# I - V V' of the gating: summed by TensorE in PSUM and copied by ScalarE, in place of a subtraction on VectorE

## The chip, the cores and the metric

One core of a Trainium2 chip. The metric is the device time of one execution, in microseconds (us), from the first instruction to the last one's end as the runtime counts it. Less is better. In the rows PE is TensorE (PEld its weight loads), DVE is VectorE, ACT is ScalarE, POOL is GpSimd, SP is SyncE.

## The reference

Four sequences (b) of 512 tokens of 128 features pass one block: a layer norm with a shift and scale from a small vector c, a state-space (Mamba) layer, a gated sum, a second norm, and eight experts with top-2 gating. The gating is what the change touches:

```
xe        = einsum('ti,eir->ter', x, Vg)            # Vg: 8 x 128 x 64
proj      = einsum('ter,eir->tei', xe, Vg)
residuals = norm(x[:, None, :] - proj, axis=-1)     # = norm(x (I - V V')) for each expert
rw        = softmax(-residuals, axis=1)
mask      = (rw > 1/8) & top2(rw)
w         = rw * mask / sum(rw * mask)
out       = x Wp' + bp + sum_e w_e (x We_e' + be_e)
```

The state-space layer is the bulk of the work: for 16 states n and 256 channels d, h[t] = exp(delta[t] A[d,n]) h[t-1] + delta[t] x[t] B[t,n], and y[t] = sum over n of h[t] C[t,n].

## The kernel before

All arithmetic is in f32 but for some operands that are split into bf16 parts. A list `order`, written out by hand from the tables HEAD, SETUP, FRONT, BACK and TAIL and the lists SUM and SPREAD (`plan()`, lines 155 to 187), names pieces of work. Each of the five engines walks through the same list and issues what a piece means for it; between engines there are semaphores only. A number in SETUP, such as 1.16, places a piece behind the scan step of its whole part, sorted by its fraction.

A step s (64 of them: 4 sequences by 16 states) is: TensorE spreads a row of B over 128 partitions into the one bank Bps (`spread_B`, line 1270; for the first 6 steps from f32 rows, 16 partitions); VectorE multiplies it with dx into Dps, once per half of the channels (line 938), and scans each half, hs (line 981); ScalarE makes the decay factors dA three steps ahead (line 676); GpSimd multiplies hs with C into prod (line 559); TensorE adds prod to Yps with the identity (`nsum`, line 1267). TensorE may not write Bps for step s + 1 before both products of step s are done, so VectorE and TensorE wait for each other once a step.

HEAD is all that comes before the first scan. In it TensorE multiplies V with itself (pieces pe_V0 and pe_V1, line 1404): 8 experts, 64 rows each, into two of the three shared banks G. Behind it TensorE has Bps of step 0 (line 1277), then in the piece "first" a fill of 12 matmuls of zeros that nothing reads (`stay_busy`, line 1290), then Bps of step 1. `bank_plan` hands the banks G out in turn and makes each user wait for the release of the one before.

M, the eight matrices I - V V', is 128x8x128. VectorE makes it in the piece vec_V behind the first part of scan step 1: it subtracts each bank from the identity (line 1093), right behind the low part of the split of B (`low`, line 518) and ahead of the scan of step 2. TensorE reads M in the pieces pe_ra and pe_rb (line 1435), once per tile of 128 tokens.

V is loaded by SyncE as the ninth of its loads into a part of the tile ew, which is free until the experts' sums (`V = ew[0:RV, 0]`, line 408); the biases b9 lie in the next two parts. On ScalarE the piece act_hi (line 789, the cast of the high part of B and C to bf16) comes behind the eighth dA; VectorE's vec_rest (line 1049) needs it. GpSimd's first work behind its set-up (selB, skipD, line 547) is the piece soft_sum1 (line 493).

Of the kernel before, what the change touches and what calls it, by code (L numbers as in the profile page):

```python
# [16 lines left out]
ALU = mybir.AluOpType  # L17
# [5 lines left out]
P = 128  # L23
# [7 lines left out]
NE = 8  # L31
RV = 64
# [97 lines left out]

SETUP = {
    "act_hi": 0.06, "vec_gcol": 0.27, "vec_rest": 0.68, "act_mid": 0.69,
    "split_b0": 0.85, "split_b1": 0.86, "pe_gate0": 1.14, "vec_low": 1.15, "vec_V": 1.16, "pe_gate1": 1.83,
    "pe_z0": 2.34, "act_gate0": 2.50, "pe_z1": 2.94, "act_z0": 3.03, "act_gate1": 3.08, "split_b2": 3.11,
    "act_z1": 3.70, "split_b3": 4.30, "pool_wog": 4.45
}
# [75 lines left out]
def adaln_mamba_experts(nc, x, W_in, taps, smalls, W_x, W_out, We_Wp, be_bp, VgT, cT, wmod, eye, rows_dram, out):  # L212
    order, unmasked = plan()
    with ExitStack() as ctx:
# [9 lines left out]
        def sem(name):  # L224
# [9 lines left out]
            "c_in", "wm_in", "wm_rest_in", "ident_in", "small_in", "win_in", "wx_in", "wo_in", "v_in", "w9_in",  # L234
            "b9_in"))

        (blank_ready, one3_clear, one3_ready, reset_ready, Ae_ready, A_ready, V_done, M_ready, b9_clear, b_hi, b_rest, b_mid, b_low_rest,
         b_ready) = map(sem, (
            "blank_ready", "one3_clear", "one3_ready", "reset_ready", "Ae_ready", "A_ready", "V_done", "M_ready", "b9_clear", "b_hi", "b_rest",
            "b_mid", "b_low_rest", "b_ready"))  # L240

        (cth_ready, ch_ready, csig_ready, cs_ready, mod_done, mod_ready, gate_done,
# [19 lines left out]
        (y_ready, wout_done, x2_ready, xT2_done, h2T_ready) = map(sem, (  # L262
            "y_ready", "wout_done", "x2_ready", "xT2_done", "h2T_ready"))

        (ra_done, rb_done, sqa_some, sqa_done, sqb_some, sqb_done, lr_ready, res_ready, rmin_ready, gd_ready, ge_ready,
         lt_ready, eq_ready, eql_ready, cnt_ready, rank_ready, gs_ready, msk_ready,
         keep_ready, fw_ready, sw_ready, swz_ready, rsw_ready, w_ready) = map(sem, (
            "ra_done", "rb_done", "sqa_some", "sqa_done", "sqb_some", "sqb_done", "lr_ready", "res_ready", "rmin_ready",
            "gd_ready", "ge_ready", "lt_ready", "eq_ready", "eql_ready", "cnt_ready", "rank_ready",
            "gs_ready", "msk_ready", "keep_ready", "fw_ready", "sw_ready",  # L270
            "swz_ready", "rsw_ready", "w_ready"))

        (c_done, ew_some, ew_ready, quad_ready, pair_ready, total_ready, based_ready, gated_ready, out_ready, stored, base_done,
         base_ready, mix_ready, mix_gated, s_done, half_gated, half_ready, passing_ready, any_done, flag_ready, wout_half, x2_half, xT2_half, h2T_some, sqf_done, r2_done) = map(sem, (
            "c_done", "ew_some", "ew_ready", "quad_ready", "pair_ready", "total_ready", "based_ready", "gated_ready", "out_ready",
            "stored", "base_done", "base_ready", "mix_ready", "mix_gated", "s_done", "half_gated", "half_ready", "passing_ready",
            "any_done", "flag_ready", "wout_half", "x2_half", "xT2_half", "h2T_some", "sqf_done", "r2_done"))
        normT_done = [xT_done, xT2_done]
        xn_some = sem("xn_some")
        mean_negated = [sem(f"mean_negated{i}") for i in range(2)]  # L280


# [123 lines left out]
        ew = sb("ew", [P, NT, NE, P])  # L406
        base = sb("base", [P, T])
        V = ew[0:RV, 0]
        b9 = ew[0:NP3 * 32, 1:3].rearrange("r j e o -> r (j e o)")[:, 0:(NE + 1) * P]
        acc = sb("acc", [P, NT, P])  # L410

# [119 lines left out]
        def _(pool):  # L531
# [14 lines left out]
            for h in range(NH):  # L546
                pool.tensor_tensor(skipD[:, h], ident[:, :], Dsk[:, h:h + 1].to_broadcast([P, P]), ALU.mult
                                   ).then_inc(skip_ready, 1)

            def piece(name, q):  # L550
                if name == "scan":
# [104 lines left out]
        def _(act):  # L656
# [41 lines left out]
            def piece(name, q):  # L698
# [12 lines left out]
                elif name == "mod_rest":  # L711
                    act.wait_ge(mod_done, 2)
                    act.copy(mod[:, 2:4], Yps[:, 0, 2 * NB:4 * NB].rearrange("p (k b) -> p k b", k=2)).then_inc(mod_ready, 1)
                    act.activation(mod1[:, 2:4], Yps[:, 0, 2 * NB:4 * NB].rearrange("p (k b) -> p k b", k=2), ACT.Identity,
                                   bias=1.0).then_inc(mod_ready, 1)
                elif name in ("act_gate0", "act_gate1"):
                    i = int(name[-1])
                    act.wait_ge(gate_done, i + 1)
# [137 lines left out]
                elif name[:5] == "sq_ra":  # L856

                    j = int(name[-1])
                    k = NT * q + j
                    g = G[banks[(f"pe_ra{j}", q)][0]]  # L860
                    act.wait_ge(ra_done, k + 1)
                    for e in range(NE // 2):
                        act.activation(g[:, e * P:(e + 1) * P], g[:, e * P:(e + 1) * P], ACT.Square,  # L863
                                       accum_out=r2[:, q, j, e:e + 1]
                                       ).then_inc(sqa_some if e < NE // 2 - 1 else sqa_done, 1)
                elif name[:5] == "sq_rb" and q < NB - 1:
                    j = int(name[-1])
                    k = NT * q + j
                    g = G[banks[(f"pe_rb{j}", q)][0]]
                    act.wait_ge(rb_done, k + 1)  # L870
                    for e in range(NE // 2):
                        act.activation(g[:, e * P:(e + 1) * P], g[:, e * P:(e + 1) * P], ACT.Square,  # L872
                                       accum_out=r2[:, q, j, NE // 2 + e:NE // 2 + e + 1]
                                       ).then_inc(sqb_some if e < NE // 2 - 1 else sqb_done, 1)
                elif name == "act_sqrt":
                    if q < NB - 1:
                        act.wait_ge(sqa_done, NT * (q + 1))
                        act.wait_ge(sqb_done, NT * (q + 1))
                    else:
                        act.wait_ge(r2_done, 2 * NT)  # L880
                    if q > 0:
                        act.wait_ge(res_ready, q)
                    act.activation(lr[:, :, :], r2[:, q], ACT.Ln, bias=tiny).then_inc(lr_ready, 1)
                    act.wait_ge(lr_ready, q + 1)
                    if q > 0:
                        act.wait_ge(rmin_ready, q)
                        act.wait_ge(ge_ready, NT * q)
                    act.activation(res[:, :, :], lr[:, :, :], ACT.Exp, scale=0.5).then_inc(res_ready, 1)
                elif name == "act_gexp":
                    if q > 0:  # L890
                        act.wait_ge(keep_ready, q)
                    if q < NB - 1:
                        act.wait_ge(rmin_ready, q + 1)
                        for j in range(NT):
                            act.activation(ge[:, j], res[:, j], ACT.Exp, scale=-1.0, bias=rmin[:, j:j + 1]).then_inc(ge_ready, 1)
                    else:
                        act.wait_ge(gd_ready, 1)
                        act.activation(ge[:, :, :], gd[:, :, :], ACT.Exp).then_inc(ge_ready, NT)
                elif name[:5] == "act_c":
                    j, i = int(name[5]), int(name[6])  # L900
                    act.wait_ge(c_done, NE * q + 2 * j + i + 1)
                    act.wait_ge(w_ready, q + 1)
                    if turn(q) > 0:
                        act.wait_ge(total_ready, min(turn(q), NB - 1) if q <= NB else turn(q))
                    if q == NB:
                        act.wait_ge(s_done, 2)
                    c = expert_bank(q, j, i)
                    for e in range(4):
                        act.activation(ew[:, j, 4 * i + e], c[:, e * P:(e + 1) * P], ACT.Identity,  # L909
                                       scale=w[:, j, 4 * i + e:4 * i + e + 1]).then_inc(ew_some if e < 3 else ew_ready, 1)  # L910
                elif name == "act_base":
                    act.wait_ge(base_done, q + 1)
                    if q > 0:
                        act.wait_ge(based_ready, q)
                    else:
                        act.wait_ge(gates_ready, 2)
                    cols = T if q < NB - 1 else 2 * P
                    act.copy(base[:, 0:cols], G[g[0]][:, 0:cols]).then_inc(base_ready, 1)
# [11 lines left out]
        def _(vec):  # L930
# [27 lines left out]
            def piece(name, q):  # L958
# [127 lines left out]
                                             ).then_inc(delta_ready, 1)  # L1086
                elif name == "delta_x0" and q == 0:
                    delta_x(vec, q, int(name[-1]))
                elif name == "vec_V":
                    for i in range(2):  # L1090
                        b = banks[(f"pe_V{i}", 0)][0]
                        vec.wait_ge(V_done, i + 1)
                        vec.tensor_tensor(M[:, 4 * i:4 * i + 4], ident[:, :].unsqueeze(1).to_broadcast([P, 4, P]),
                                          G[b][:, :].rearrange("p (e i) -> p e i", e=4), ALU.subtract
                                          ).then_inc(M_ready, 1)
                elif name in ("vec_y0", "vec_y1"):

                    h = int(name[-1])
# [145 lines left out]
        def _(pe):  # L1244
# [50 lines left out]
            def piece(name, q):  # L1295
# [103 lines left out]
                elif name in ("pe_V0", "pe_V1"):  # L1399
                    i = int(name[-1])  # L1400
                    g = shared(name, q)
                    pe.wait_ge(v_in, 16)
                    for e in range(4):
                        mm = pe.matmul(g[:, e * P:(e + 1) * P], V[:, 4 * i + e], V[:, 4 * i + e], start=True, stop=True)
                    mm.then_inc(V_done, 1)
                elif name == "pe_wout":
                    g = shared(name, q)
# [128 lines left out]
```

## Time and profile before

| what | us |
|---|---|
| median of 3 runs | 318.6 (317.61 to 320.3) |
| the profiled execution's own time | 318.71 |
| its span, first to last instruction | 316.9 |
| V V' on TensorE | 20.66 to 22.71 |
| the fill of 12 matmuls | 23.82 to 28.09 |
| the two subtractions of M on VectorE | 37.34 to 38.61 |

The profile is one execution. A start and a duration in its rows count from the span's start. An engine's instructions overlap a little, so start to start is what one holds its engine for, and the duration is a bit longer. The granted clock (PEclk) is TensorE's: 1.00 is 2.4 GHz, 0.50 is 1.2 GHz.

### The profile page before, as it was taken

To read this page: it belongs to the slowest core of one execution; us is meant where nothing else is said; L and a number is where in the kernel's file an instruction comes from. 1 tells how busy PE (TensorE), PEld (TensorE's weight loads), DVE (VectorE), ACT (ScalarE), POOL (GpSimd) and SP (SyncE) were. 2 spreads that over 40 slices of the span, in tenths; PEclk is the share of its full clock that TensorE was granted. 3 is DMA by queue.
4 is the path that set the end of the run, shared out by engine and by line. 5 is a ranking of instruction groups with operands and counts; after the bars stand their busy time and mean duration, and the time that the engine had idled before them with its cause. 6 is when DMAs were issued, how large, how long until landed. Compare 5 with 4: busy or idle time off the path is not lost.

```text
span 316.9 us, 4155 instructions
## 1 busy us (share of the span) xinstructions
PE 292.5 (92%) x864; PEld 136.6 (43%) x864; DVE 285.8 (90%) x456; ACT 237.9 (75%) x616; POOL 246.5 (78%) x176
## 2 busy tenths in 40 slices
PE   4997999999998999999998989999899999996994
PEld 4552444344434443344453424344434345443454
DVE  3569999999999999999999998999999999946792
ACT  2277769999989998878798999974966975542641
POOL 4005998999999999975999999995699997399000
PEclk9997699999999999999999989999999999999999
DMA  7605121033124222310110421232022131000101
GB/s 212 159 4 167 34 68 66 16 101 84 39 81 113 65 74 73 100 67 33 66 69 5 153 80 34 68 114 85 34 64 72 52 94 53 2 2 0 33 0 39
DMA packets 15001, 21.19 MB, mean 67 GB/s; under 512 B 1655, under 2 KB 6267, under 8 KB 14974
## 3 DMA queue, kind: packets, MB, share of 16 engines
q1 hardware_dynamic: 14678, 20.76, 22.0%
q8 instruction: 9, 0.15, 0.2%
q10 hardware_dynamic: 296, 0.13, 0.2%
q14 instruction: 18, 0.15, 0.2%
HBM read 19.71 MB, written 1.18 MB: 66 GB/s over the span
## 4 chain that ended last, share of the span: by engine, by line
issue 39%; PE 25%; DVE 22%; ACT 8%; POOL 3%; DMA 1%; ACTq 0%; DVEq 0%; POOLq 0%
DVE hs L981 8%; DVE Dps L938 6%; PE Yps L1267 4%; PE G L1359 3%; ACT dA L676 3%; POOL prod L559 2%; PE G L1435 2%; PE Bps L1277 2%; PE G L1470 1%; PE G L1345 1%; PE G L1479 1%; PE Yps L1265 1%; PE G L1367 1%; DVE xn L1014 1%; DMA taps<-in_taps 1%
## 5 line engine op out<-in xcount | busy, mean ns | idle before, releaser
L559 POOL TENSOR_TENSOR prod<-hs,C_sb 128x1024 f32<-128x1024 f32 (+1 forms) x64 | 147.7, 2320 | 19.3 <-DVE hs L981 19.0
L981 DVE TENSOR_TENSOR_SCAN hs<-dA,Dps 128x512 f32<-128x512 f32 x128 | 148.6, 1200 | 0.2
L1267 PE MATMUL Yps<-prod,ident 128*128 128x512 f32 x256 | 121.0, 602 | 1.8 <-POOL prod L559 1.4
L676 ACT ACTIVATE dA<-delta,A 128x511 f32<-128x511 f32 x128 | 83.4, 724 | 3.3 <-DVE delta L1085 2.7
L938 DVE TENSOR_TENSOR Dps<-dx,Bps 128x512 f32<-128x512 f32 x128 | 81.3, 679 | 2.6 <-PE Bps L1283 1.5
L1267 PEld LDWEIGHTS Yps<-prod,ident 128*128 128x128 f32 x256 | 48.5, 193 | 56.9 <-issue 49.1
L909 ACT ACTIVATE ew<-G,w 128x128 f32<-128x128 f32 x104 | 28.3, 432 | 16.4 <-PE G L1470 8.9
L1435 PE MATMUL G<-M,h2T 128*128 128x512 f32 x64 | 30.4, 592 | 0.0
L1283 PE MATMUL Bps<-bc,selB 96*128 96x512 bf16 x58 | 22.5, 387 | 4.8 <-DVE Dps L938 4.7
L1470 PE MATMUL G<-W,h2T 128*128 128x512 f32 x52 | 26.6, 591 | 0.0
L1359 PE MATMUL G<-hT,Wc 128*128 128x512 f32 (+3 forms) x56 | 25.9, 606 | 0.0
L493 POOL TENSOR_TENSOR dlog<-dlog,dw 128x512 f32<-128x512 f32 x7 | 9.3, 1327 | 16.6 <-DVE dlog L493 16.6
L1283 PEld LDWEIGHTS Bps<-bc,selB 96*128 96x128 bf16 x58 | 5.7, 98 | 28.3 <-DVE Dps L938 20.7
L1435 PEld LDWEIGHTS G<-M,h2T 128*128 128x128 f32 x64 | 12.1, 190 | 12.1 <-issue 10.7
L863 ACT ACTIVATE G<-G 128x128 f32<-128x128 f32 x48 | 12.5, 260 | 6.2 <-PE G L1435 6.2
L1359 PEld LDWEIGHTS G<-hT,Wc 128*128 128x128 f32 x56 | 10.9, 198 | 13.6 <-issue 13.5
L619 POOL TENSOR_TENSOR ew<-ew 128x512 f32<-128x512 f32 x12 | 15.7, 1306 | 0.0
L872 ACT ACTIVATE G<-G 128x128 f32<-128x128 f32 x48 | 12.4, 259 | 2.6 <-PE G L1435 2.6
L684 ACT ACTIVATE xn<-x_sb,shift,rstd 128x128 f32<-128x128 f32 x24 | 9.8, 480 | 3.3 <-POOL shift L591 3.3
L1470 PEld LDWEIGHTS G<-W,h2T 128*128 128x128 f32 x52 | 9.9, 191 | 5.5 <-issue 4.3
L923 ACT ACT_TABLE_LOAD x9 | 11.5, 1283 | 0.2
L1469 PE MATMUL G<-b9s,one 96*128 96x512 bf16 x26 | 9.9, 380 | 1.0 <-ACT ew L909 1.0
(202 smaller groups left out, 402.4 us busy)
## 6 DMA issues: line engine op xcount, KB each, us to landing
C_sb<-rows_dram SPq DMA_DIRECT2D x64, 256.0 KB, 3.1
x_sb<-in_x SPq DMA_DIRECT2D x4, 256.0 KB, 6.1
out<-x_sb SPq DMA_DIRECT2D x3, 256.0 KB, 2.4
W<-in_W SPq DMA_DIRECT2D x1, 576.0 KB, 7.4
Win<-in_W_in SPq DMA_DIRECT2D x1, 256.0 KB, 4.2
wm<-in_wmod SPq DMA_DIRECT2D x1, 256.0 KB, 4.5
ew<-in_VgT SPq DMA_DIRECT2D x1, 256.0 KB, 6.9
out<-x_sb SPq DMA_DIRECT2D x2, 128.0 KB, 2.5
```

The costliest lines, as they stand in the source:

```text
L559: pool.tensor_tensor(prod[:, s % NPB, 0:halves], hs[:, s % NHB, 0:halves], C_sb[:, s % NC].unsqueeze(1).to_broadcast([P, halves, T]), ALU. ...
L619: pool.tensor_tensor(ew[:, j, 0:4], ew[:, j, 0:4], ew[:, j, 4:8], ALU.add).then_inc(quad_ready, 1)
L676: act.activation(dA[:, s % ND, h, 1:T], delta[:, q % 2, h, 1:T], ACT.Exp, scale=A[:, h, n:n + 1]).then_inc(dA_half if h == 0 else dA_ready, 1)
L863: act.activation(g[:, e * P:(e + 1) * P], g[:, e * P:(e + 1) * P], ACT.Square, accum_out=r2[:, q, j, e:e + 1]).then_inc(sqa_some if e < NE ...
L909: act.activation(ew[:, j, 4 * i + e], c[:, e * P:(e + 1) * P], ACT.Identity, scale=w[:, j, 4 * i + e:4 * i + e + 1]).then_inc(ew_some if e ...
L938: vec.tensor_tensor(Dps[:, h], dx[:, q % 2, h], Bps[:, s % NBK], ALU.mult).then_inc(dBx_ready, 1)
L981: vec.tensor_tensor_scan(hs[:, s % NHB, h], dA[:, s % ND, h], Dps[:, h], 0.0, ALU.mult, ALU.add).then_inc(scan_done, 1)
L1267: mm = pe.matmul(Yps[:, h], ident[:, :], prod[:, s % NPB, h], start=False, stop=(n == NS - 1))
L1283: pe.matmul(Bps[:, s % NBK], selB[0:NR, n:n + 1].to_broadcast([NR, P]), bc[:, q % 2], start=True, stop=True).then_inc(Bps_done, 1)
L1359: mm = pe.matmul(g[:, i:], Wc[:, KC - 1 - i, h * P:(h + 1) * P], hT[:, q % 2, 0:T - i], start=(i == 0), stop=(i == KC - 1))
L1435: pe.matmul(g[:, :], h2T[:, q, j * P:(j + 1) * P], M[:, 4 * i:4 * i + 4].rearrange("p e i -> p (e i)"), start=True, stop=True).then_inc(ra ...
L1470: pe.matmul(c, h2T[:, q % NB, j * P:(j + 1) * P], W9[:, i * T:(i + 1) * T], start=False, stop=True).then_inc(c_done, 1)
```

## The change

GpSimd multiplies V by -1 into a further part of ew (negV), behind skipD. For each expert TensorE first writes the identity into PSUM (identity times identity) and then adds negV times V. The banks so hold M, and ScalarE copies them out in two new pieces, act_V0 and act_V1, at 0.02 and 0.03 of SETUP: behind the eighth dA of step 0 and ahead of act_hi (0.06). VectorE's piece vec_V is gone. TensorE's V group waits for negV in place of V's load. Three semaphores of which only a count is kept (sqa_some, sqb_some, ew_some) become one, some_done, which nothing waits for.

```diff
 SETUP = {
...
-    "split_b0": 0.85, "split_b1": 0.86, "pe_gate0": 1.14, "vec_low": 1.15, "vec_V": 1.16, "pe_gate1": 1.83,
+    "split_b0": 0.85, "split_b1": 0.86, "pe_gate0": 1.14, "vec_low": 1.15, "act_V0": 0.02, "act_V1": 0.03, "pe_gate1": 1.83,
...
         V = ew[0:RV, 0]
+        negV = ew[0:RV, 3]
...
+            pool.wait_ge(v_in, 16)
+            pool.tensor_tensor(negV, V, part_of["neg"][0:RV, 0:1].unsqueeze(2).to_broadcast([RV, NE, P]), ALU.mult).then_inc(negV_ready, 1)
...
+                elif name in ("act_V0", "act_V1"):
+                    i = int(name[-1])
+                    act.wait_ge(V_done, i + 1)
+                    act.copy(M[:, 4 * i:4 * i + 4].rearrange("p e i -> p (e i)"), G[banks[(f"pe_V{i}", q)][0]][:, :]).then_inc(M_ready, 1)
...
-                elif name == "vec_V":
-                    for i in range(2):
-                        b = banks[(f"pe_V{i}", 0)][0]
-                        vec.wait_ge(V_done, i + 1)
-                        vec.tensor_tensor(M[:, 4 * i:4 * i + 4], ident[:, :].unsqueeze(1).to_broadcast([P, 4, P]),
-                                          G[b][:, :].rearrange("p (e i) -> p e i", e=4), ALU.subtract
-                                          ).then_inc(M_ready, 1)
...
                 elif name in ("pe_V0", "pe_V1"):
                     i = int(name[-1])
                     g = shared(name, q)
-                    pe.wait_ge(v_in, 16)
+                    pe.wait_ge(negV_ready, 1)
                     for e in range(4):
-                        mm = pe.matmul(g[:, e * P:(e + 1) * P], V[:, 4 * i + e], V[:, 4 * i + e], start=True, stop=True)
+                        pe.matmul(g[:, e * P:(e + 1) * P], ident[:, :], ident[:, :], start=True, stop=False)
+                        mm = pe.matmul(g[:, e * P:(e + 1) * P], negV[:, 4 * i + e], V[:, 4 * i + e], start=False, stop=True)
                     mm.then_inc(V_done, 1)
```

The order on VectorE around the scans of steps 1 and 2, before (L981 is a scan of half a step, L938 a product, L518 the low part, L1093 the subtraction):

```order
L981 SCALAR_TENSOR_TENSOR hs<-dA,Dps 128x512 x2
L938 TENSOR_TENSOR Dps<-dx,Bps 128x512 x2
L518 TENSOR_TENSOR bc<-rest,midt 32x512
L1093 TENSOR_TENSOR M<-ident,G 128x512 x2
L981 SCALAR_TENSOR_TENSOR hs<-dA,Dps 128x512 x2
```

and now, where the lines of the kernel have moved by up to 8 (L989 the scan, L946 the product, L519 the low part):

```order
L989 SCALAR_TENSOR_TENSOR hs<-dA,Dps 128x512 x2
L946 TENSOR_TENSOR Dps<-dx,Bps 128x512 x2
L519 TENSOR_TENSOR bc<-rest,midt 32x512
L989 SCALAR_TENSOR_TENSOR hs<-dA,Dps 128x512 x2
L946 TENSOR_TENSOR Dps<-dx,Bps 128x512 x2
```

The two subtractions are gone, and the scan of step 2 follows the low part. On ScalarE, around the first dA and act_hi, before (L713 and L714 the modulation, L676 dA, L789 act_hi, L692 and L696 the next norm):

```order
L713 COPY mod<-Yps 128x8
L714 ACTIVATE mod<-Yps 128x8
L676 ACTIVATE dA<-delta,A 128x511 x8
L789 CAST bc<-G 96x512
L692 ACTIVATE lnv<-mv,small 128x4
L696 ACTIVATE rstd<-lnv 128x4
```

and now (L723 the new copies, L797 act_hi):

```order
L717 COPY mod<-Yps 128x8
L718 ACTIVATE mod<-Yps 128x8
L680 ACTIVATE dA<-delta,A 128x511 x8
L723 COPY M<-G 128x512 x2
L797 CAST bc<-G 96x512
L696 ACTIVATE lnv<-mv,small 128x4
L700 ACTIVATE rstd<-lnv 128x4
```

Two copies have come ahead of act_hi. On TensorE, from the rest of the modulation (L1306) to Bps of step 1, before (L1404 V V', L1277 Bps, L1290 the fill):

```order
L1306 MATMUL Yps<-c_s,wm 128x4 x4
L1404 MATMUL G<-ew 128x128 x8
L1277 MATMUL Bps<-rows,ident 128x512
L1290 MATMUL Yps<-blank 128x512 x12
L1277 MATMUL Bps<-rows,ident 128x512 x2
```

and now the end of it (the pair of L1405, the identity, and L1406, negV times V, stands eight times in a row, the last one here):

```order
L1405 MATMUL G<-ident 128x128
L1406 MATMUL G<-ew 128x128
L1278 MATMUL Bps<-rows,ident 128x512
L1291 MATMUL Yps<-blank 128x512 x12
L1278 MATMUL Bps<-rows,ident 128x512 x2
```

Eight matmuls became sixteen ahead of Bps of step 0, the fill and Bps of step 1.

## Rows read from the trace of the kernel before

**Rows 1.** Page: busy us (share of the span) and instructions of each engine.

```profile
PE 292.5 (92%) x864; PEld 136.6 (43%) x864; DVE 285.8 (90%) x456; ACT 237.9 (75%) x616; POOL 246.5 (78%) x176
```

**Rows 2.** Chain that ended last, 19 to 45 us: start us, us, what.

```profile
26.20 0.69 DVE Dps L938
...
31.36 2.07 PE Bps L1277 x2
...
39.81 1.05 PE Bps L1277 x2
```

**Rows 3.** Timeline of TensorE: start us, us, engine line op out<-in xcount [idle before].

```profile
20.66 2.05 PE L1404 MATMUL G<-ew 64*128 64x128 f32 x16
22.64 1.26 PE L1277 MATMUL Bps<-rows,ident 16*128 16x512 f32 x2
23.82 4.27 PE L1290 MATMUL Yps<-blank 128*128 128x512 bf16 x12
28.85 1.12 PE L1277 MATMUL Bps<-rows,ident 16*128 16x512 f32 x2 [0.76 <-DVE Dps L938]
```

**Rows 4.** Windows, all engines: stretch and its us, busy us and instructions of each, PEclk, DMA share, GB/s.

```profile
20.60:22.60 2.00, 2.00 (x18) 1.90 (x17) 1.93 (x5) 2.00 (x4) 0.00 (x0) 1.00 0.00 0
...
23.50:26.90 3.40, 3.40 (x9) 1.15 (x9) 3.35 (x4) 1.31 (x2) 2.17 (x2) 0.50 0.56 147
...
31.30:37.10 5.80, 5.75 (x7) 2.18 (x8) 5.73 (x17) 4.14 (x10) 5.28 (x6) 0.50 0.17 48
```

**Rows 5.** Timeline of VectorE, 31 to 46 us.

```profile
32.72 0.68 DVE L1049 TENSOR_TENSOR rest<-G,bc 64x512 f32<-64x512 f32 x1
...
37.34 1.27 DVE L1093 TENSOR_TENSOR M<-ident,G 128x512 f32<-128x512 f32 x2
38.54 2.31 DVE L981 TENSOR_TENSOR_SCAN hs<-dA,Dps 128x512 f32<-128x512 f32 x2
40.90 1.29 DVE L938 TENSOR_TENSOR Dps<-dx,Bps 128x512 f32<-128x512 f32 x2
...
45.01 1.29 DVE L938 TENSOR_TENSOR Dps<-dx,Bps 128x512 f32<-128x512 f32 x2 [0.58 <-PE Bps L1277]
```

**Rows 6.** Timeline of ScalarE, 26 to 42.3 us.

```profile
30.61 0.56 ACT L789 CAST bc<-G 96x512 bf16<-96x512 f32 x1
32.39 0.30 ACT L692 ACTIVATE lnv<-mv,small 128x4 f32<-128x4 f32 x1 [1.22 <-DVE mv L956]
...
41.49 0.78 ACT L748 ACTIVATE hT<-G,mod 128x512 f32<-128x512 f32 x1 [2.80 <-PE G L1324]
42.16 0.58 ACT L719 COPY gate<-G 128x512 f32<-128x512 f32 x1
```

**Rows 7.** Timeline, 0 to 42 us: GpSimd, and SyncE's load of V; last, V's landing.

```profile
4.70 0.56 SPq L449 DMA_DIRECT2D ew<-in_VgT  x1
...
6.08 0.76 POOL L547 TENSOR_TENSOR skipD<-ident,small 128x128 f32<-128x128 f32 x2
...
23.44 1.68 POOL L493 TENSOR_TENSOR dlog<-dlog,dw 128x512 f32<-128x512 f32 x1 [16.61 <-DVE dlog L493]
...
36.86 2.78 POOL L602 TENSOR_TENSOR ew<-ew,b9s 32x1152 f32<-32x1152 f32 x1
...
ew<-in_VgT SPq DMA_DIRECT2D x1, 256.0 KB, 6.9
...
L559 POOL TENSOR_TENSOR prod<-hs,C_sb 128x1024 f32<-128x1024 f32 (+1 forms) x64 | 147.7, 2320 | 19.3 <-DVE hs L981 19.0
```

**Rows 8.** Timeline of VectorE, 11 to 31 us.

```profile
13.05 2.32 DVE L1031 SCALAR_TENSOR_TENSOR dw<-G,small,dw 128x511 f32<-128x511 f32 x3
...
24.03 1.65 DVE L528 TENSOR_TENSOR dx<-delta,xconv 128x512 f32<-128x512 f32 x1
```

**Rows 9.** Chain, 280 to 290 us: a fill of the same form near the end.

```profile
283.82 1.29 PE Bps L1290 x6
```

**Rows 10.** Instructions that read or write the tile M.

```profile
L1435 PE MATMUL G<-M,h2T x64: 590/592/601, 115.8 to 298.5; 128*128 128x512 f32 x64
```

More of the change, by code:

```diff
@@ L235, in adaln_mamba_experts @@
             "b9_in"))
-        (blank_ready, one3_clear, one3_ready, reset_ready, Ae_ready, A_ready, V_done, M_ready, b9_clear, b_hi, b_rest, b_mid, b_low_rest,
+        (blank_ready, one3_clear, one3_ready, reset_ready, Ae_ready, A_ready, negV_ready, V_done, M_ready, b9_clear, b_hi, b_rest, b_mid, b_low_rest,
          b_ready) = map(sem, (
-            "blank_ready", "one3_clear", "one3_ready", "reset_ready", "Ae_ready", "A_ready", "V_done", "M_ready", "b9_clear", "b_hi", "b_rest",
+            "blank_ready", "one3_clear", "one3_ready", "reset_ready", "Ae_ready", "A_ready", "negV_ready", "V_done", "M_ready", "b9_clear", "b_hi", "b_rest",
             "b_mid", "b_low_rest", "b_ready"))
@@ L263, in adaln_mamba_experts @@
             "y_ready", "wout_done", "x2_ready", "xT2_done", "h2T_ready"))
-        (ra_done, rb_done, sqa_some, sqa_done, sqb_some, sqb_done, lr_ready, res_ready, rmin_ready, gd_ready, ge_ready,
+        (ra_done, rb_done, sqa_done, sqb_done, lr_ready, res_ready, rmin_ready, gd_ready, ge_ready,
          lt_ready, eq_ready, eql_ready, cnt_ready, rank_ready, gs_ready, msk_ready,
          keep_ready, fw_ready, sw_ready, swz_ready, rsw_ready, w_ready) = map(sem, (
-            "ra_done", "rb_done", "sqa_some", "sqa_done", "sqb_some", "sqb_done", "lr_ready", "res_ready", "rmin_ready",
+            "ra_done", "rb_done", "sqa_done", "sqb_done", "lr_ready", "res_ready", "rmin_ready",
             "gd_ready", "ge_ready", "lt_ready", "eq_ready", "eql_ready", "cnt_ready", "rank_ready",
@@ L271, in adaln_mamba_experts @@
             "swz_ready", "rsw_ready", "w_ready"))
-        (c_done, ew_some, ew_ready, quad_ready, pair_ready, total_ready, based_ready, gated_ready, out_ready, stored, base_done,
+        (c_done, ew_ready, quad_ready, pair_ready, total_ready, based_ready, gated_ready, out_ready, stored, base_done,
          base_ready, mix_ready, mix_gated, s_done, half_gated, half_ready, passing_ready, any_done, flag_ready, wout_half, x2_half, xT2_half, h2T_some, sqf_done, r2_done) = map(sem, (
-            "c_done", "ew_some", "ew_ready", "quad_ready", "pair_ready", "total_ready", "based_ready", "gated_ready", "out_ready",
+            "c_done", "ew_ready", "quad_ready", "pair_ready", "total_ready", "based_ready", "gated_ready", "out_ready",
             "stored", "base_done", "base_ready", "mix_ready", "mix_gated", "s_done", "half_gated", "half_ready", "passing_ready",
@@ L278, in adaln_mamba_experts @@
         normT_done = [xT_done, xT2_done]
-        xn_some = sem("xn_some")
+        xn_some, some_done = sem("xn_some"), sem("some_done")
         mean_negated = [sem(f"mean_negated{i}") for i in range(2)]
@@ L864, in piece @@
                                        accum_out=r2[:, q, j, e:e + 1]
-                                       ).then_inc(sqa_some if e < NE // 2 - 1 else sqa_done, 1)
+                                       ).then_inc(some_done if e < NE // 2 - 1 else sqa_done, 1)
                 elif name[:5] == "sq_rb" and q < NB - 1:
@@ L873, in piece @@
                                        accum_out=r2[:, q, j, NE // 2 + e:NE // 2 + e + 1]
-                                       ).then_inc(sqb_some if e < NE // 2 - 1 else sqb_done, 1)
+                                       ).then_inc(some_done if e < NE // 2 - 1 else sqb_done, 1)
                 elif name == "act_sqrt":
@@ L909, in piece @@
                         act.activation(ew[:, j, 4 * i + e], c[:, e * P:(e + 1) * P], ACT.Identity,
-                                       scale=w[:, j, 4 * i + e:4 * i + e + 1]).then_inc(ew_some if e < 3 else ew_ready, 1)
+                                       scale=w[:, j, 4 * i + e:4 * i + e + 1]).then_inc(some_done if e < 3 else ew_ready, 1)
                 elif name == "act_base":
```

## The prediction

> **What bounds the kernel now.** I read the page first: TensorE busy 92%, VectorE 90%, GpSimd 78%, ScalarE 75% [rows 1]. Such shares say only that there is no idle engine to lean on. The change touches one short stretch and what leads to it: the making of the gating matrices M around the first scans (20 to 45 us of a 316.9 us span). So I went on to the chain that ended last there, then to each engine's timeline, then to the granted clock of the same stretches.
>
> The chain runs through VectorE until its product Dps of step 1 is out (31.31), then through TensorE: Bps of step 2 from 31.36 to 33.43, then skip products and sums to the end of Bps of step 3 at 40.86, and so on, with ScalarE's gate copy between, to the Bps that VectorE's product at 45.01 waited for [rows 2, 5, 6]. TensorE is slow here: between 31.3 and 37.1 its granted clock is 0.50, the 1.2 GHz level [rows 4], and two matmuls of Bps with 16 rows take 2.07 us, where the same pair took 1.12 us at 28.85 under the 2.4 GHz level [rows 2, 3]. VectorE also works without a gap, but it is not ahead: its product at 40.90 starts 0.04 us after TensorE ends Bps of step 3 (40.86), and the one at 45.01 has waited 0.58 us for TensorE [rows 5]. So the subtraction of M, at 37.34 to 38.54, stands on an engine which at 40.9 meets a TensorE that is exactly as late. That is the main reading.
>
> **The VectorE part.** It removes two subtractions. They hold VectorE for 1.20 us start to start (37.34 to 38.54; busy 1.27) [rows 5]. Without them the scan of step 2 starts and ends 1.20 us earlier (about 39.7), and what is late next is Bps of step 3, which TensorE ends at 40.86 whatever VectorE does: it stands last in a queue that has run without a gap since 31.36 [rows 2]. VectorE then waits about 1.2 us. Its product at 40.90 stays where it is. Bounds of the gain: 0, if TensorE's stage keeps its length, and 1.20 + 0.58 = 1.78 us, if TensorE is so much quicker that VectorE waits neither at 40.90 nor at 45.01. I take 0, as the rows show TensorE's queue full. That M is ready sooner is worth nothing either: TensorE reads it first at 115.8 [rows 10], and the two banks that come free sooner are next wanted at 40.8.
>
> **The ScalarE part.** Two copies of 128x512 from PSUM now stand between the eighth dA and the cast that splits off bc. The same form takes 0.58 us (the copy of the gate) [rows 6], so 2 x 0.58 = 1.16 us. The cast stood at 30.61 to 31.17, and after it ScalarE idled 1.22 us until VectorE's statistics released the next instruction at 32.39 [rows 6]. The cast now ends at 31.17 + 1.16 = 32.33. Who waits for it: VectorE's subtraction behind the statistics, which starts at 32.72, and the logarithm at 32.39. Both are still later, by 0.39 and 0.06 us. Cost 0; without that idle time it would be up to 1.16 us, and if the copies took 0.78 us each, as the hT form does [rows 6], the cast would end at 32.73, level with VectorE's need, and the logarithm would be 0.4 us late; that is the upper bound here.
>
> **The GpSimd part.** One multiplication of 64x1024 is added behind skipD, which ends at 6.84; GpSimd's next work is at 23.44, after 16.61 us of idle time [rows 7]. The load of V is issued at 4.70 and takes 6.9 us to land, so V is there at about 11.6, or 12.2 if the count starts at the end of the issue [rows 7]. No row has this shape. 128x1024 takes 2.32 us [rows 7], my value; the bounds are 1.7 us (the dlog of 128x512, half the elements) and 8 x 0.38 = 3.0 us (eight times a skipD of 128x128) [rows 7]. Ready by 15.2 at the latest; TensorE asks for it at 20.66 [rows 3]. Behind the new wait on GpSimd's queue stands only the sum of dlog, at 23.44: cost 0. If V came 6 us later, TensorE would stand with Bps of step 0 and the fill behind it.
>
> Beside whom does it run? From 11.6 to about 14.5 VectorE does the convolution (the chain's own work, 13.05 to 15.37) [rows 8]. GpSimd can hold VectorE up: dx, two operands from SBUF, took 1.65 us beside GpSimd's dlog, and ended 0.56 us after it [rows 7, 8]. But the three convolution steps read one operand from PSUM, as did the two subtractions of M, which ran beside GpSimd's 36.86 to 39.64 and took 0.6 us each start to start [rows 5, 7]. I take 0, with an upper bound of 2.2 us, the overlap of 12.26 to 14.5.
>
> **The TensorE part.** Eight matmuls of V with itself (16 instructions, since f32 goes in two) become 32 instructions. The group starts at 20.66 and what follows starts at 22.64: 1.98 us for 16, 0.124 us each [rows 3]. The 16 with the identity are of the same 128 columns, so + 16 x 0.124 = 1.98 us, and the group ends at 24.62. Bps of step 0 takes 1.26 us more: 25.88. VectorE wants it at 26.20 [rows 2], so 0.3 us is left and nothing moves. Behind it stands the fill of 12 matmuls, then Bps of step 1, which waits for VectorE's product until 28.85 anyway [rows 3]. The fill starts at 25.8. At the 2.4 GHz level six such matmuls take 1.29 us, as in the fill near the end [rows 9], twelve 2.58: the fill ends at 28.4, and Bps of step 1 still starts at 28.85. Cost 0. At the 1.2 GHz level it would be late.
>
> In the trace of before the clock was 1.00 in the V group (20.6 to 22.6), and 0.50 from 23.5 to 26.9 [rows 4]. It rose again within the fill, which took 4.27 us [rows 3], between twelve matmuls at 2.4 GHz (2.58) and twelve at 1.2 GHz (5.2, as one lasts 0.43, twice 1.29 / 6). Before it fell, TensorE had been busy all the time, but with operands of 64 rows (V), 16 rows (Bps) and matmuls of 4 columns. The added matmuls are of 128 rows, and they stand just there. I take it that they more likely hold the clock up than not; no row shows it.
>
> The Trainium skill's TensorE: Matmul & The Clock Gate (What's actually happening) says that the throttled state is the default and activity releases it. Taken by busy time alone it would have kept the clock at 23.5, and the trace disagrees, with TensorE busy 2.00 of 2.00 us just before the fall [rows 4]. By that rule the longer group could only help, and that is the faster rival below.
>
> **The sum.** 0 (VectorE) + 0 (ScalarE) + 0 (GpSimd) + 0 (TensorE) on the profiled execution's 318.71 us (span 316.9 and 1.8 around it): 318.7 us, 0.1 above the median of 318.6. The merged semaphores change no wait.
>
> **Rivals.**
> A, slower: the clock falls at about 23.4 as before, and now the longer V group and Bps of step 0 lie under it. At 23.4, 22 of 32 instructions are done; 10 are left at about 0.21 to 0.25, so the group ends near 25.6; Bps of step 0 takes 2.07 us there: 27.7 against 26.20 for VectorE, + 1.5 us. If the clock rises in the fill as it did, the fill takes 2.6 us to 30.2, Bps of step 1 starts 1.5 us late, and so does the whole TensorE stage: 320.2 us. If the fill too is under 1.2 GHz (12 x 0.43 = 5.2 us, to 32.8, then 2.07 for Bps), it is 34.9 against 29.98: + 4.9 us, 323.6. It decides once the fill ends after 28.85. For it: the clock did fall at that place. Against: the added rows, and that a later fill under 2.4 GHz would shorten the slow stretch from 31.3.
> B, faster: the greater activity holds the clock up beyond 30.4 or makes it rise early in the stage of 31.3 to 37.1. At twice the rate its 5.8 us would be 2.9; then VectorE is the bound, without M: - 1.2 to - 1.8 us, 317.5 to 316.9. For it: a full queue from 31.36. Against: TensorE still stands from 29.97 to 31.36 for VectorE [rows 2, 3], and the clock fell behind that. The Trainium skill's rule above leads here.
> C: the convolution is held up by GpSimd, + 2.2 us, 320.9; against it the subtractions' rows.
> D: the change doesn't take work off the path but puts it there, on ScalarE: its cast comes too late by the two copies, + 1.16 us: 319.9. Against it the idle 1.22 us [rows 6].
>
> **How the numbers follow.** The forecast has 0.45, A 0.30, B 0.17, C and D 0.04 each. A measurement of this kernel tells about 1% (3.2 us) from no change. Only A's upper part passes it, about a quarter of A, and a remainder for what I don't see: slower 0.09. Faster by 3.2 us needs more than B's bound: 0.04. Within 1%: 0.87. The range reaches down to B's end, 316.8, and up past A's lower end and C to 321.2.
>
> **What would show it.** After: the V group with 32 instructions in about 4 us; PEclk 1.00 through 23.5 to 26; the fill ending before 28.8; ScalarE's cast ending near 32.3 and VectorE's subtraction still at 32.7; on VectorE a new wait of about 1.2 us for Bps at 40.9. A product of step 0 later than 26.2, or a fill that ends after 28.85, is rival A; TensorE at 1.00 in 31 to 37 is B; convolution steps of over 0.8 us are C. The forecast is wrong if the wait at 40.9 doesn't appear and the end has moved.

## The result, and the profile after

The changed kernel takes 326.38 us (median of 22 runs, 319.95 to 327.97), the kernel before, beside it, 319.49 us (22 runs, 317.13 to 322.8): 2.2% or 6.9 us slower by the medians. The ratio drawn from the runs within 1.5% of each kernel's fastest is 1.0094, interval 1.0058 to 1.013, but 16 of the changed kernel's 22 runs lie above that line (the six below it have a median of 322.8 us), so I go by the medians. The runs line up with the granted clock averaged over the run: 319.95 us at 0.995, 325.3 at 0.971, 327.9 at 0.961. Much of the loss thus goes with the clock: the one run at 0.995 took about as long as the kernel before. No trace of it was kept, and what the longer V group costs with the clock at 1.00 throughout is not shown. The profiled execution took 325.31 us, its span is 323.4.

Timeline of the changed kernel, TensorE and its weight loads, around the V group (L1405 the identity, L1406 negV times V, L1278 Bps, L1291 the fill):

```profile
21.00 0.30 PEld L1405 LDWEIGHTS G<-ident 128*128 128x128 f32 x2
21.03 0.47 PE L1405 MATMUL G<-ident 128*128 128x128 f32 x2
21.43 0.29 PEld L1406 LDWEIGHTS G<-ew 64*128 64x128 f32 x2
21.43 0.48 PE L1406 MATMUL G<-ew 64*128 64x128 f32 x2
21.84 0.30 PEld L1405 LDWEIGHTS G<-ident 128*128 128x128 f32 x2
21.84 0.49 PE L1405 MATMUL G<-ident 128*128 128x128 f32 x2
...
27.67 0.29 PEld L1278 LDWEIGHTS Bps<-rows,ident 16*128 16x128 f32 x2
27.68 1.81 PE L1278 MATMUL Bps<-rows,ident 16*128 16x512 f32 x2
```

The group runs from 21.03 to 27.68: 6.65 us for 32 instructions, 0.208 us each, where before 16 took 1.98 us, 0.124 each [rows 3]. Look at the starts: a weight load starts with its matmul (both at 21.43, both at 21.84) and not ahead of it, and there is 0.41 us from one matmul (x2: two instructions) to the next. The clock is not the reason, as the windows of the same kernel show (stretch, its us, then PE, PEld, DVE, ACT, POOL, then PEclk):

```profile
23.50:27.90 4.40, 4.40 (x22) 3.19 (x22) 3.14 (x4) 1.88 (x3) 2.79 (x2) 1.00 0.55 164
28.00:34.50 6.50, 6.50 (x14) 1.64 (x12) 3.73 (x4) 4.56 (x9) 1.02 (x2) 0.50 0.29 94
```

The clock is 1.00 up to the end of the group and falls right behind it, near 28.0. Bps of step 0, 5.04 us later than before, and the fill meet the 1.2 GHz level. Timeline, all engines:

```profile
11.19 1.89 POOL L552 TENSOR_TENSOR ew<-ew,small 64x1024 f32<-64x1024 f32 x1 [4.33 <-DMA ew<-in_VgT]
...
13.07 2.32 DVE L1039 SCALAR_TENSOR_TENSOR dw<-G,small,dw 128x511 f32<-128x511 f32 x3
...
29.42 5.30 PE L1291 MATMUL Yps<-blank 128*128 128x512 bf16 x12
29.53 0.70 DVE L946 TENSOR_TENSOR Dps<-dx,Bps 128x512 f32<-128x512 f32 x1 [2.82 <-PE Bps L1278]
...
31.04 1.04 ACT L723 COPY M<-G 128x512 f32<-128x512 f32 x2
...
31.98 0.58 ACT L797 CAST bc<-G 96x512 bf16<-96x512 f32 x1
...
34.65 1.18 PE L1278 MATMUL Bps<-rows,ident 16*128 16x512 f32 x2
35.87 1.29 DVE L946 TENSOR_TENSOR Dps<-dx,Bps 128x512 f32<-128x512 f32 x2 [2.40 <-PE Bps L1278]
...
45.79 1.29 DVE L946 TENSOR_TENSOR Dps<-dx,Bps 128x512 f32<-128x512 f32 x2 [0.28 <-PE Bps L1278]
```

| place | before | after | later by |
|---|---|---|---|
| V group starts | 20.66 | 21.03 | 0.37 |
| Bps of step 0 starts | 22.64 | 27.68 | 5.04 |
| first product of step 0 | 26.20 | 29.53 | 3.33 |
| Bps of step 1 starts | 28.85 | 34.65 | 5.80 |
| product of step 3 | 40.90 | 45.79 | 4.89 |
| own time of the profiled execution | 318.71 | 325.31 | 6.60 |

The values of before are those of [rows 2, 3, 5]. The V group is 4.67 us longer, starts 0.37 later, and Bps behind it takes 1.81 us in place of 1.26; before, Bps ended 2.30 us ahead of VectorE's need, so 3.33 of the sum reach VectorE. The fill, at 0.43 us a matmul in place of a mixture, adds 2.5 more. About 0.9 come back by step 3, where VectorE no longer has the 1.20 us of M but waits 0.28. From there the shift stays: 4.89 us at step 4 (45.01 and 49.90), 4.80 at the last product of all (274.68 and 279.48).

The last 1.8 us come behind the scans: TensorE's products with M have a mean of 621 ns after, 592 before, 32.1 us busy against 30.4, in a stretch near 299 us where the clock was 0.50. The profiles of e4, e7 and e8 below have such a fall too (means of 613, 621 and 621 ns), and e8 is the kernel before with six matmuls more: from its last product to the end it takes 43.8 us, the changed kernel 43.9, the kernel before 42.2. So these 1.8 us are not shown to come from the change.

### The profile page after: what moved, and what is told of

It is laid out like the page before. It is cut to its first block, busy times and chain, and to the rows that moved or that the text cites. A ratio compares the mean times of both kernels' runs of the same rounds, so it can differ in the third digit from the quotient of the medians.

```text
span 323.4 us, 4188 instructions
## 1 busy us (share of the span) xinstructions
PE 299.4 (93%) x880; PEld 140.1 (43%) x880; DVE 284.7 (88%) x454; ACT 238.7 (74%) x618; POOL 248.2 (77%) x177
## 4 chain that ended last, share of the span: by engine, by line
issue 35%; PE 23%; DVE 18%; POOL 15%; ACT 6%; DMA 1%; ACTq 0%; DVEq 0%; POOLq 0%
POOL prod L563 9%; DVE hs L989 7%; DVE Dps L946 5%; PE Yps L1268 3%; PE G L1437 3%; ACT dA L680 2%; PE Yps L1291 2%; PE G L1360 1%; PE G L1472 1%; PE G L1346 1%; PE G L1481 1%; PE G L1375 1%; PE G L1406 1%; PE G L1405 1%; DVE stats L958 1%
## 5 line engine op out<-in xcount | busy, mean ns | idle before, releaser
L989 DVE TENSOR_TENSOR_SCAN hs<-dA,Dps 128x512 f32<-128x512 f32 x128 | 148.7, 1202 | 0.2
L946 DVE TENSOR_TENSOR Dps<-dx,Bps 128x512 f32<-128x512 f32 x128 | 81.3, 680 | 8.0 <-PE Bps L1278 6.1
L1437 PE MATMUL G<-M,h2T 128*128 128x512 f32 x64 | 32.1, 621 | 0.0
```

The costliest lines, as they stand in the source:

```text
L946: vec.tensor_tensor(Dps[:, h], dx[:, q % 2, h], Bps[:, s % NBK], ALU.mult).then_inc(dBx_ready, 1)
L989: vec.tensor_tensor_scan(hs[:, s % NHB, h], dA[:, s % ND, h], Dps[:, h], 0.0, ALU.mult, ALU.add).then_inc(scan_done, 1)
L1437: pe.matmul(g[:, :], h2T[:, q, j * P:(j + 1) * P], M[:, 4 * i:4 * i + 4].rearrange("p e i -> p (e i)"), start=True, stop=True).then_inc(ra ...
```

## The experiments

Every time is a median with its number of runs, beside the kernel before on the same chip; ratios are to the kernel before, with their intervals, drawn as above.

**e1: the TensorE part alone, in the kernel before.**

```diff
                     for e in range(4):
+                        pe.matmul(g[:, e * P:(e + 1) * P], ident[:, :], ident[:, :], start=True, stop=True)
                         mm = pe.matmul(g[:, e * P:(e + 1) * P], V[:, 4 * i + e], V[:, 4 * i + e], start=True, stop=True)
```

> The kernel before with the eight identity matmuls added to the V group in alternation, and nothing else (M still subtracted on VectorE; the V matmuls restart the sums). Theory 1 (the TensorE part alone makes the loss): the V group takes 6.65 us in place of 1.98, Bps of step 1 starts about 5.8 us late, time 324 to 328 us, near the changed kernel's 326. Theory 2 (the loss is in the moved work on ScalarE and GpSimd or in the wait for negV): the V group may be long but the time stays within 2 us of the kernel before, 317 to 321.

Measured: 324.60 us (6 runs, 323.85 to 328.1) against 319.98; ratio 1.0137 (1.0083 to 1.0192). The V group runs from 20.92 to 27.56, 6.64 us. Timeline of TensorE in e1:

```profile
20.92 0.47 PE L1404 MATMUL G<-ident 128*128 128x128 f32 x2
21.31 0.48 PE L1405 MATMUL G<-ew 64*128 64x128 f32 x2
21.73 0.49 PE L1404 MATMUL G<-ident 128*128 128x128 f32 x2
...
27.56 1.70 PE L1277 MATMUL Bps<-rows,ident 16*128 16x512 f32 x2
29.20 5.30 PE L1290 MATMUL Yps<-blank 128*128 128x512 bf16 x12
```

Theory 1 holds: eight matmuls more on TensorE, with VectorE, ScalarE and GpSimd as before, make the loss.

**e2: all but the TensorE part.** The identities are left out of the changed kernel.

```diff
-                        pe.matmul(g[:, e * P:(e + 1) * P], ident[:, :], ident[:, :], start=True, stop=False)
-                        mm = pe.matmul(g[:, e * P:(e + 1) * P], negV[:, 4 * i + e], V[:, 4 * i + e], start=False, stop=True)
+                        mm = pe.matmul(g[:, e * P:(e + 1) * P], negV[:, 4 * i + e], V[:, 4 * i + e], start=True, stop=True)
```

> The changed kernel without the identity matmuls (M is then - V V', so the gating is another one). Theory 1: the V group is back at 16 instructions and 2 us, nothing is late, 317 to 320 us, and VectorE shows a new wait of up to 1.2 us before the product of step 3. Theory 2: still 324 to 328 us.

Measured: 319.47 us (12 runs) against 319.98; ratio 0.9981 (0.9947 to 1.0015), no difference. Timeline of VectorE in e2, the product of step 3:

```profile
37.54 2.31 DVE L989 TENSOR_TENSOR_SCAN hs<-dA,Dps 128x512 f32<-128x512 f32 x2
41.34 1.29 DVE L946 TENSOR_TENSOR Dps<-dx,Bps 128x512 f32<-128x512 f32 x2 [1.49 <-PE Bps L1278]
```

The scan follows the low part at once, and then VectorE waits 1.49 us for TensorE: the subtractions' time turned into a wait, as forecast.

**e3: grouped.** Four identities first, then four V matmuls, in each bank.

```diff
                     for e in range(4):
                         pe.matmul(g[:, e * P:(e + 1) * P], ident[:, :], ident[:, :], start=True, stop=False, ...)
+                    for e in range(4):
                         mm = pe.matmul(g[:, e * P:(e + 1) * P], negV[:, 4 * i + e], V[:, 4 * i + e], start=False, stop=True, ...)
```

> The changed kernel with the four identities of a bank first and then its four V matmuls, so that operands of 128 and of 64 rows change place 4 times and not 16. Theory 1a (each change of row count costs TensorE a stop, some 0.17 us): the V group shrinks from 6.65 to 4.3 to 4.7 us. Theory 1b (the second matmul must wait for the first one's sum in the same 128 columns): also shorter, as the pairs are apart. Neither (the pace of 0.208 us is that of an identity product): still 6.6 us. With the group at 4.5 us the time should fall to 320 to 325.

In this order the sums in PSUM are not I - V V' for every expert, and the gating is another one; the instructions are the same in number and shape. The Trainium skill's PSUM — Partial Sum Buffer (Terms) says that a matmul with the start flag clears the written bits of the whole bank in its quadrants, and by that a later identity's start lets an earlier expert's product overwrite and not add. No run here shows the bits themselves. Measured: 319.56 us (12 runs); ratio 0.9993 (0.9957 to 1.0028). Timeline of TensorE in e3:

```profile
21.67 1.14 PE L1405 MATMUL G<-ident 128*128 128x128 f32 x8
22.73 1.16 PE L1407 MATMUL G<-ew 64*128 64x128 f32 x8
23.82 1.16 PE L1405 MATMUL G<-ident 128*128 128x128 f32 x8
24.91 1.16 PE L1407 MATMUL G<-ew 64*128 64x128 f32 x8
25.99 1.12 PE L1278 MATMUL Bps<-rows,ident 16*128 16x512 f32 x2
```

The same 32 instructions take 4.32 us (21.67 to 25.99) in place of 6.65. Both readings, 1a and 1b, allow for this; the pace of a product with the identity is not the reason.

**e4: filled with zeros to 128 rows, in alternation.**

```diff
+            vec.memset(ew[RV:, 0], 0.0).then_inc(blank_ready, 1)
+            vec.memset(ew[RV:, 3], 0.0).then_inc(blank_ready, 1)
...
-            pe.wait_ge(blank_ready, 2)
+            pe.wait_ge(blank_ready, 4)
...
-                        mm = pe.matmul(g[:, e * P:(e + 1) * P], negV[:, 4 * i + e], V[:, 4 * i + e], start=False, stop=True)
+                        mm = pe.matmul(g[:, e * P:(e + 1) * P], ew[:, 3, 4 * i + e], ew[:, 0, 4 * i + e], start=False, stop=True)
```

> The changed kernel with V and negV filled with zeros to 128 rows (two memsets on VectorE before the first work), pairs in alternation as in the change. Theory 1a: no change of row count, the V group runs at about 0.12 us an instruction, 4.0 us for 32. Theory 1b: still 6.65 us. This run tells 1a from 1b.

Measured: 319.93 us (12 runs); ratio 0.9984 (0.9946 to 1.0022). Timeline of e4, two pairs of the V group with weight loads and matmuls in order of time, then VectorE's product of step 3:

```profile
21.89 0.30 PEld L1408 LDWEIGHTS G<-ew 128*128 128x128 f32 x2
22.00 0.39 PE L1408 MATMUL G<-ew 128*128 128x128 f32 x2
...
22.12 0.30 PEld L1407 LDWEIGHTS G<-ident 128*128 128x128 f32 x2
...
22.23 0.39 PE L1407 MATMUL G<-ident 128*128 128x128 f32 x2
...
25.45 1.12 PE L1280 MATMUL Bps<-rows,ident 16*128 16x512 f32 x2
...
42.54 1.29 DVE L946 TENSOR_TENSOR Dps<-dx,Bps 128x512 f32<-128x512 f32 x2 [1.78 <-PE Bps L1280]
```

The group takes 3.75 us (21.70 to 25.45), 0.117 us each, though each product with V still adds onto the identity written just before it. So 1b falls and 1a stands: what costs is the step between operands of 64 and of 128 rows. With equal rows each load starts 0.11 us ahead of its matmul; in the changed kernel it starts with it. (6.65 - 3.75) / 16 = 0.18 us a step. The same kernel again, beside e9: 319.49 us (10 runs), ratio 0.9982 (0.9942 to 1.0022).

> e4 once more beside it on the same chip: 319 to 321 us, level with the kernel before, V group 3.7 to 4.0 us.

**e10: filled to 96 rows only.** As e4, with ew[RV:96] and ew[0:96] in its places.

> As e4, but V and negV filled up to 96 rows only, so that 128 and 96 rows alternate. In the trace of before the base piece alternates a product of 96 rows with one of 128 at full pace. Theory 1a': only the step between 64 and 128 rows stops TensorE: the V group takes 3.7 us as in e4, time 319 to 321 us. Rival: any change of row count stops it: 6.6 us and 323 to 328 us.

Measured: 319.13 us (10 runs) against 320.10; ratio 0.9993 (0.9966 to 1.0021). Timeline of TensorE in e10:

```profile
20.41 0.47 PE L1407 MATMUL G<-ident 128*128 128x128 f32 x2
20.60 0.30 PEld L1408 LDWEIGHTS G<-ew 96*128 96x128 f32 x2
20.71 0.39 PE L1408 MATMUL G<-ew 96*128 96x128 f32 x2
20.82 0.30 PEld L1407 LDWEIGHTS G<-ident 128*128 128x128 f32 x2
...
24.15 1.12 PE L1280 MATMUL Bps<-rows,ident 16*128 16x512 f32 x2
```

3.74 us for the group: between 96 and 128 rows there is no stop.

**e5 and e6: no fill**, in the changed kernel and in the kernel before.

```diff
-FILL = 12
+FILL = 0
```

> The changed kernel without the fill of 12 matmuls. In its trace the first product of step 0 is 3.3 us late (29.53 against 26.20) and the second product of step 1 starts 5.8 us late (35.87 against 30.03); the other 2.5 us are the fill, which runs at 1.2 GHz and ends at 34.65. Theory F (the fill carries these 2.5 us): Bps of step 1 starts as soon as the second product of step 0 ends, near 32.2, and step 1 starts near 34; the time falls by 1 to 2 us against the changed kernel, to 324 to 325.5 us. Rival (the fill is needed, the clock stays low for longer without it): no gain or slower, 326 to 330 us.

> The kernel before without the fill, as the other arm of the run before. Bps of step 1 starts at 28.85 in any case, so the fill gives no wait here, and what is left is its effect on the clock: if it holds the clock up, 320 to 323 us; if it has none, 318.5 to 320.5 us.

Measured: e5 323.02 us (10 runs), 3.4 under the changed kernel's 326.38 (not run side by side), ratio to before 1.0123 (1.0088 to 1.0158); e6 320.79 (10 runs) against 319.58, ratio 1.003 (0.9995 to 1.0066). Timeline of TensorE in e5:

```profile
28.48 1.12 PE L1278 MATMUL Bps<-rows,ident 16*128 16x512 f32 x2
32.35 2.04 PE L1278 MATMUL Bps<-rows,ident 16*128 16x512 f32 x2 [2.75 <-issue]
```

Bps of step 1 starts at 32.35 and not at 34.65. The gain is greater than the 1 to 2 us I expected of it. A fill that gives a little in the kernel before, if anything, costs about 3.4 us by these medians once what stands ahead of it is late.

**e7, e8, e9: six more matmuls of the fill behind Bps of step 1**, where TensorE stands idle for 1.4 us: in e4, in the kernel before and in the changed kernel.

```diff
                     spread_B(1)
+                    stay_busy(6, Yps[:, 0])
```

> The changed kernel with V and negV filled to 128 rows (as e4) and six more matmuls of the fill behind Bps of step 1, where TensorE stands idle for 1.4 us. In e4's trace VectorE waits 1.78 us for Bps of step 3, as TensorE's stage from Bps of step 2 on runs at 1.2 GHz. Theory G: the six matmuls (1.3 us at 2.4 GHz) keep the clock up into that stage, the wait shrinks below 0.5 us and the time falls by 1 to 2 us against e4, to 317.5 to 319. Rival: the clock falls all the same and they are late themselves, 0 to + 1.5 us, 320 to 321.5.

> The kernel before with the same six matmuls behind Bps of step 1. Theory G: here VectorE has M to subtract and is as late as TensorE, so a quicker TensorE gives at most 0.58 us: 319 to 320, about 1.2 us more than e7. If e7 and e8 come out alike, the saved VectorE time is worth nothing even then.

> The changed kernel (V of 64 rows) with the six matmuls of e7 behind Bps of step 1. If the padding to 128 rows is needed, as the loss is made in the V group and in the fill behind it, this stays at 323 to 328 us, within 2 us of the changed kernel's 326.4. If the six matmuls alone repair the clock and with it the time, it comes to 318 to 321.

Measured: e7 317.40 us (12 runs, 317.08 to 318.47), ratio 0.9932 (0.9909 to 0.9956); e8 317.94 (12 runs), 0.9952 (0.9925 to 0.998), both against 319.58; e9 322.55 (10 runs, 318.45 to 325.1) against 319.64, ratio 1.0052 (1.001 to 1.0093). e7 once more:

> The best version once more: 317.0 to 318.5 us, 0.4% to 0.9% under the kernel before.

317.63 us (12 runs) against 320.10; ratio 0.9927 (0.9898 to 0.9956). Windows of e7, the stage that was slow (columns as above):

```profile
30.40:37.00 6.60, 6.26 (x19) 2.56 (x19) 6.53 (x19) 5.78 (x13) 5.83 (x5) 1.00 0.25 89
```

Timeline of e7, the added matmuls and VectorE's products of steps 1 and 3:

```profile
30.44 1.47 PE L1293 MATMUL Yps<-blank 128*128 128x512 bf16 x6
...
30.58 1.26 DVE L946 TENSOR_TENSOR Dps<-dx,Bps 128x512 f32<-128x512 f32 x2
...
40.13 1.25 DVE L946 TENSOR_TENSOR Dps<-dx,Bps 128x512 f32<-128x512 f32 x2
```

PEclk is 1.00 through the stage, against 0.50 before [rows 4], and e4's wait of 1.78 us for TensorE at the product of step 3 is gone. Timeline of e8, TensorE and VectorE:

```profile
21.57 2.05 PE L1405 MATMUL G<-ew 64*128 64x128 f32 x16
...
24.83 2.54 PE L1290 MATMUL Yps<-blank 128*128 128x512 bf16 x11 [0.16 <-issue]
...
30.94 1.27 DVE L938 TENSOR_TENSOR Dps<-dx,Bps 128x512 f32<-128x512 f32 x2
...
41.69 1.25 DVE L938 TENSOR_TENSOR Dps<-dx,Bps 128x512 f32<-128x512 f32 x2
```

From the product of step 1 to that of step 3 it is 9.55 us in e7; in e8 it is 10.75: the 1.20 us of M, to the hundredth. At the end only 0.5 us (317.40 against 317.94) is left of it, and the intervals overlap. The two profiles show when it goes: counted from the product of step 1, e7's lead is 0.88 us at about 63 us and 0.62 at about 91, holds to 184, and is lost when e7's clock stands at 0.50 from 186 to 188 and e8's does not; at the last product the two are level (242.35 and 242.33 us). They are single executions, and why the clock fell in one of them stays open. So theory G holds for e7; for e8 it fell, as I expected 319 to 320: a faster stage is worth 1.6 us to the kernel before too.

e9 came out between its two cases. Its three runs at a mean clock of 0.995 took 318.45, 320.06 and 320.27 us, the other seven, at 0.974 to 0.989, 321.33 to 325.1. The profiled execution shows how wide the changed kernel's loss can be. Timeline of TensorE in e9:

```profile
22.39 0.48 PE L1407 MATMUL G<-ew 64*128 64x128 f32 x2
23.22 0.50 PE L1407 MATMUL G<-ew 64*128 64x128 f32 x2
...
24.37 0.79 PE L1407 MATMUL G<-ew 64*128 64x128 f32 x2
25.81 0.79 PE L1407 MATMUL G<-ew 64*128 64x128 f32 x2
...
31.43 5.30 PE L1291 MATMUL Yps<-blank 128*128 128x512 bf16 x12
```

Here the clock fell at about 23.6, within the V group: from one product with V to the next it is 0.83 us ahead of the fall and 1.44 behind. The fill starts 2 us later still than in the changed kernel's profile. Up to that point the two kernels issue the same instructions, and yet the clock fell near 23.6 in one execution and near 28.0 in the other.

## Why the prediction was wrong

The time lies outside the stated range (316.8 to 321.2), and the case that had the greatest chance did not come.

- **The TensorE part** is the step that failed, and in it one term: "the 16 with the identity are of the same 128 columns, so + 16 x 0.124 = 1.98 us". I took the pace of a run of equal instructions for one in which 64 and 128 rows take turns. The measured term is + 4.67 us (e1: 6.64 us for the group; e4 and e10: 3.75 and 3.74 with 128 and 96 rows). I gave this term no bounds. With 3.75 us for the group, as in e4, the rest of the forecast holds: 319.93 against 319.98.
- **The clock** missed too: the sum of 0 took the fill at 2.4 GHz, 2.58 us, and in the changed kernel's profile it took 5.30. I thought that 128-row matmuls more likely hold the clock up than not. In e4 and e7 it was up from the V group through the fill, but so it was in e8, whose V group has 64 rows only, as before; and with the added 128-row matmuls it fell within the group in e9. So the rows don't decide it, and what does stays open.
- **Rival A** had the place, the point at which it decides (the fill ends after 28.85: it ended near 34.6) and, in its upper part, the fill at 1.2 GHz (5.2 us, measured 5.30), with a chance of 0.30. Its first step, a fall near 23.4 within the V group, is not in the changed kernel's profile, where the group ran at 1.00 throughout; it came in e9's. Its prices, 320.2 to 323.6, were built on the same 0.124 us and so fell short of 326.4. The chance of 0.09 for slower by over 1% was too low.
- **VectorE**: right where the V group is short. The new wait was forecast at about 1.2 us and came as 1.49 (e2) and 1.78 us (e4); the gain was 0 (e2: 0.9981, 0.9947 to 1.0015). In the changed kernel itself the wait was 0.28 us, as TensorE's stage held the 1.2 GHz level for 3.2 us (38.2 to 41.4) in place of 5.8, and still nothing was gained: e1, which keeps the subtractions, has its product of step 3 at 46.52 against 45.79, and that of step 4 at 49.94 against 49.90.
- **ScalarE**: right. The copies took 1.04 us (1.16 forecast); in e2 the cast ended at 32.33, and VectorE's subtraction behind it started at 32.92, as late against the product of step 1 as before.
- **GpSimd**: right that it costs nothing. The multiplication took 1.89 us (2.32 forecast), from 11.19 on, and ended at 13.08, as the three convolution steps began (13.07, 2.32 us as before [rows 8]); the collision that rival C needs did not arise. Rival D falls with e2.
- **Rival B** did not come, but e7 shows its mechanism at work when the clock is held: 317.4, within its 316.9 to 317.5.

The Trainium skill's TensorE: Matmul & The Clock Gate (Packing small matmuls, The mechanism) says, in its list of what overlaps, that a weight load overlaps a matmul in flight only when their row groups differ. These traces show otherwise: with 128 rows behind 128, and 96 beside 128, the load ran 0.11 us ahead of its matmul, and with 64 beside 128 it did not. The measurement decides.

## What to carry to other kernels

Take the pace of a TensorE group only from rows with the same sequence of row counts; where 64 and 128 rows alternate, pad the small operand with zeros to 96 or 128, or group equal ones. Work added ahead of a fill is not hidden by it: the fill is not shortened (5.30 us after, 4.27 before) and is now late itself. Ask of a saved microsecond whom its engine meets next; here VectorE met a TensorE at half clock, and six matmuls of zeros in TensorE's gap were worth more (1.6 us) than the whole change was meant to move. Where the clock sets the price, don't read a loss from one execution: the changed kernel's runs span 8 us.

## What the runs showed of the hardware that I had not expected

- A step between f32 operands of 64 and of 128 rows costs TensorE about 0.18 us at the 2.4 GHz level ((6.65 - 3.75) / 16); a step between 96 and 128 rows costs nothing that shows (3.74 us for the same 32 instructions).
- In TensorE's pause of 1.4 us behind Bps with its 16 rows the clock fell in the kernel before (near 30.3), and in e4 0.5 us behind it (near 32.9); with six matmuls of zeros in it the clock stayed at 1.00 to 50 us in e7 and e8, and their runs spread less (317.08 to 318.47 and 317.1 to 319.83, against 317.42 to 323.42).
- The same instructions do not meet the same clock in every execution: the fill of 12 behind the 64-row V group took 4.27 us in the profile of before, in good part at 1.2 GHz, and ran at 1.00 in e8's, where nothing ahead of it was changed.
